# A fused transformer and state-space kernel on Trainium2: the first pair of attention heads worked by halves of 512 tokens, with unread transposes ahead

## The chip, the cores and the metric

The kernel runs on one core of a Trainium2 chip. The metric is the device time of one execution in microseconds, as the median of several runs. The core has five engines that work at the same time, each through its own queue in order: TensorE (PE in the profile) multiplies and turns matrices, VectorE (DVE) and ScalarE (ACT) work on elements, GpSimd (POOL) too, and SyncE (SP) starts transfers from memory. Semaphores order the engines among each other. PSUM, where TensorE writes, has eight banks of 128 partitions by 512 words. TensorE's clock has two levels, 1.2 and 2.4 GHz, and the profile has a column, PEclk, for the granted share of the higher one.

## The reference

Two batches of 1024 tokens with 256 features go through two layers: attention, a gated layer with quantised weights, a state-space scan and a gated sparse layer. Only the first, the attention, matters here:

```
x = layernorm(x_in)                       # 2 x 1024 x 256
q, k, v = x @ Wq.T, x @ Wk.T, x @ Wv.T    # 16 heads of 128
s = clip(q @ k.T / sqrt(128), -1024, 1024) + alibi + causal mask
x_out = x_in + softmax(s) @ v @ Wo.T
```

## The kernel before, in words

Attention is worked in 16 pairs of heads, eight of batch 0 and then eight of batch 1. Matrix operands are split into a high part (`_hi`) and a rest (`_lo`), and a product is three passes: high by high, high by rest, rest by high. ScalarE writes the high part while it copies a result out of PSUM, and VectorE subtracts it from the same bank to get the rest.

A pair has Q and K of two heads (four blocks `m` of 128 by 1024 in `qk_hi` and `qk_lo`), V (two halves `v0` and `v1` of 512 tokens), and 16 rows of scores: rows 0 to 7 for the first head and 8 to 15 for the second. Row `k` has 128 query tokens and, because of the causal mask, (k mod 8 + 1) x 128 columns. Each row passes from TensorE (`pe_scores`) to ScalarE (`copy`), GpSimd (`clip`), VectorE (`mask`, which adds the bias and takes the maximum), ScalarE (`exps`, which also sums), VectorE (`recip`) and GpSimd (`norm`). Normalised rows are turned on TensorE (`pe_transposes`), copied to high part and rest (`pts`, `pt_rest`), and multiplied with V (`pe_product`).

In the loop (`body`) the tuple `USES` is TensorE's order of the large blocks. Rows 8 to 15 of the pair itself come with the first half of the turnings and products; Q, K, rows 0 to 7 and `v0` of the next pair come with the second half. Every engine has its own hand-written order of the same work, in `body` too. Two pairs of PSUM banks take the large blocks in turn, `s_bank(pos)`; banks 4 and 5 take turned blocks and 6 and 7 the sums of the products.

Before the first `body` the kernel must do what the pair before would have done, and this is the start that the change touches. One transfer brings all of batch 0 (`tokens(0)`, L335), then the weights follow. VectorE makes statistics of eight tiles of 128 tokens (`dve_norm_stats`, L1446), GpSimd takes the power -0.5 of eight variances (`pool_norm`, L2171), VectorE normalises (`dve_norm_xn`, L1453), TensorE turns the tiles by halves of 512 tokens (`pe_norm`, L433), ScalarE and VectorE split them (`act_norm`, L958; `dve_norm_lo`, L1459). All four turned blocks must be there (`n_lo` 4, L597) before TensorE makes the four blocks of Q and K, 12 matmuls each over 1024 tokens (`pe_qk`, L467), in the two pairs of banks by turns, so that block 2 waits for block 0 to be split. Then come rows in the loop's order `LOAD_ROWS` (4, 6, 5, 1, 0, 2, 3), the turning of batch 1's tokens behind the fourth of them, the value product `v0` (`pe_v`, L480), and row 7. The first turning of the loop waits for batch 1's split (`n_lo` 8, L615) and for the normalised rows 0 to 3 (`norm_done`, L530).

In the loop's first passage `v1` stands in banks 2 and 3, and row 13 uses these next: it waits for the rest of `v1` (`v_rest`, L1503), which on VectorE stands behind the mask of row 12.

Of the kernel before, what the change touches and what calls it, by code (L numbers as in the profile page):

```python
# [8 lines left out]
F32 = mybir.dt.float32  # L9
# [31 lines left out]
def program(nc, x_in, slopes_in, wqk_in, wv_in, wo_in, wgu0_in, wp0_in, win_in, wx_in, wdt_in,  # L41
# [3 lines left out]
    with ctx:  # L45
# [186 lines left out]
        x_in_s, const_in = (sem("x_in0"), sem("x_in1")), sem("const_in")  # L232
# [75 lines left out]
        HALF = len(USES) // 2  # L308
        FIRST_S = 12
# [23 lines left out]
        def _(sp):  # L333
# [36 lines left out]
            tokens(0)  # L370
# [10 lines left out]
            sp.wait_ge(s_full, 4)  # L381
# [51 lines left out]
        def pe_norm(pe, n, xn, bank0=0):  # L433

            for half in range(2):
# [44 lines left out]
        def pe_v(pe, p, b, m, pos):  # L480

            pe.wait_ge(wv_lo_s, p + 1)
            for t in range(4):
                tok = (4 * m + t) * P
                cols = ps[:, s_bank(pos) + t // 2, (t % 2) * 2 * DH:(t % 2 + 1) * 2 * DH]
# [18 lines left out]
        def pe_scores(pe, k, pos):  # L504
            u, qt = k // 8, k % 8
            o, n, cuts = score_cols(qt)
            flat = ps[:, s_bank(pos):s_bank(pos) + 2, :].rearrange("p a n -> p (a n)")
# [57 lines left out]
        def pe_attention(pe):  # L565

            def use(p, b, nb, pos):
                name = USES[pos]
                if name == "v1":
                    pe_v(pe, p, b, 1, pos)  # L570
                elif name == "v0":
                    pe_v(pe, p + 1, nb, 0, pos)
                elif name == "out1":
                    pe_out(pe, p - 1, 1, pos)
                elif name == "out0":
                    pe_out(pe, p, 0, pos)
                elif name[0] == "q":
                    pe_qk(pe, p + 1, nb, int(name[2:]), pos)
                else:
                    pe_scores(pe, int(name[1:]), pos)  # L580
# [15 lines left out]
            pe_norm(pe, 0, a_xn)  # L596
            pe.wait_ge(n_lo, 4)  # L597
            for m in range(4):
                if m >= 2:
                    pe.wait_ge(s_read, m - 1)  # L600
                pe_qk(pe, 0, 0, m, m)
            pe.wait_ge(edge_zero, 2)
            for i, qt in enumerate(LOAD_ROWS[:7]):
                if i < 2:
                    pe.wait_ge(s_read, 3 + i)
                else:
                    pe.wait_ge(s_copied, i - 1)
                pe_scores(pe, qt, i)
                if i == 3:
                    pe_norm(pe, 1, a_xn1, 4)  # L610
            pe.wait_ge(s_copied, 6)
            pe_v(pe, 0, 0, 0, 7)
            pe.wait_ge(s_copied, 7)
            pe_scores(pe, LOAD_ROWS[7], 8)
# [343 lines left out]
        def act_norm(act, n, hi, bank0=0):  # L958
            for half in range(2):
# [5 lines left out]
        def act_attention(act):  # L965
# [37 lines left out]
            def copy(p, k, count, pos):  # L1003
# [3 lines left out]
                flat = ps[:, s_bank(pos):s_bank(pos) + 2, :].rearrange("p a n -> p (a n)")  # L1007
                nc.scalar.activation(prob[:, at:at + n], flat[:, o:o + n], ACT.Copy).then_inc(s_copied, 1)  # L1008

            def exps(p, k):  # L1010
                at, n = causal_row(k)
                act.wait_ge(masked, row_count(p, k, MASK_ROWS))
# [1365 lines left out]
```

## Time and profile before

| | |
|---|---|
| median of three runs | 1743.31 us (1742.61 to 1743.58) |
| profiled execution | 1743.74 us, span of the trace 1742.1 us |
| TensorE busy | 1645.9 us, 94% of the span |
| weight loads busy | 1361.7 us, 78% |
| VectorE, ScalarE, GpSimd busy | 1395.0, 1266.8, 760.1 us |
| mean granted clock of TensorE | 0.986 |

The busy shares are means over phases with different limits, so the rows below are of single stretches. The span starts a little after the execution does and ends before it; 1.6 us of the execution's time lie outside it. An idle time in brackets stands ahead of the instruction that follows it, with the engine, tile and line that ended it. The time of a matmul in a list includes a pipeline that overlaps with the next one; the cost of one in a series is the distance of the starts.

### The profile page before, as it was taken

The numbers are of one execution on the slowest core, as the hardware profiler recorded it, in microseconds if no ns is written. First come the engines' busy times: TensorE is split into PE (matmuls) and PEld (weight loads), VectorE is DVE, ScalarE is ACT, GpSimd is POOL, SyncE is SP. The second block draws the span as 40 slices with busy tenths as digits, with TensorE's granted clock in tenths as the row PEclk, the third lists the DMA queues.
The fourth block names the chain that finished last, engine by engine and source line by source line (L and its number), as shares of the span: only waits on it lengthen the run. The fifth ranks groups of instructions, "written<-read, shape, count | busy, mean of one in ns | idle before, by whom it ended". The sixth has DMA issues, their size and how long they took to land.

```text
span 1742.1 us, 31354 instructions
## 1 busy us (share of the span) xinstructions
PE 1645.9 (94%) x9536; PEld 1361.7 (78%) x9536; DVE 1395.0 (80%) x2315; ACT 1266.8 (73%) x2376; POOL 760.1 (44%) x715
## 2 busy tenths in 40 slices
PE   6899999999999999999997897879999899999998
PEld 4799889988998899988996787656557656557887
DVE  6787878887887778777876666888988788988997
ACT  3777777777777777777775553799996799994442
POOL 2544444444444454435442111039894079882000
PEclk9999999999999999999999999989999999999999
DMA  2000000000000000000000000022220032240000
GB/s 98 19 19 31 24 30 16 21 24 30 16 16 26 27 15 15 27 24 15 17 5 14 37 0 1 4 75 107 97 95 15 4 111 107 94 138 11 13 13 25
DMA packets 25089, 64.13 MB, mean 37 GB/s; under 512 B 2816, under 2 KB 8960, under 8 KB 24768
## 3 DMA queue, kind: packets, MB, share of 16 engines
q1 hardware_dynamic: 25024, 63.31, 10.7%
q8 instruction: 36, 0.59, 0.1%
q14 instruction: 29, 0.24, 0.0%
HBM read 60.94 MB, written 2.36 MB: 36 GB/s over the span
## 4 chain that ended last, share of the span: by engine, by line
PE 63%; POOL 18%; DVE 9%; issue 6%; ACT 2%; DMA 1%; POOLq 0%; DVEq 0%; SPq 0%; ACTq 0%
POOL m_h L2292 15%; PE ps L548 11%; PE ps L510 10%; PE ps L475 8%; PE ps L533 7%; PE ps L561 5%; PE ps L488 5%; PE ps L746 4%; PE ps L662 3%; PE ps L758 2%; PE ps L683 2%; PE ps L922 1%; POOL prob L2190 1%; PE ps L811 1%; POOL prob L2183 1%
## 5 line engine op out<-in xcount | busy, mean ns | idle before, releaser
L2292 POOL TENSOR_TENSOR m_h<-m_h,m_C 128x1024 f32<-128x1024 f32 x128 | 309.3, 2422 | 173.5 <-DVE m_h L2059 173.1
L2059 DVE TENSOR_TENSOR_SCAN m_h<-m_y,ps 128x1024 f32<-128x1024 f32 x128 | 291.1, 2283 | 44.4 <-PE ps L877 39.1
L2190 POOL TENSOR_SCALAR prob<-prob,rinv 128x128 f32<-128x128 f32 (+7 forms) x256 | 228.8, 900 | 211.3 <-DVE rinv L1533 204.9
L2183 POOL TENSOR_SCALAR prob<-prob 128x384 f32<-128x384 f32 (+7 forms) x256 | 186.9, 730 | 284.4 <-ACT prob L1008 275.9
L884 PE MATMUL ps<-m_h,ident 128*128 128x512 f32 x512 | 245.8, 603 | 10.7 <-POOL m_h L2292 10.7
L1499 DVE TENSOR_TENSOR pt_lo<-ps,pt_hi 128x512 fp32r<-128x512 f32 (+2 forms) x320 | 189.5, 604 | 79.5 <-ACT pt_hi L1021 77.7
L1492 DVE CUSTOM_DVE_ANT_0 prob<-prob,bias 128x640 f32<-128x640 f32 (+7 forms) x256 | 214.1, 854 | 10.0 <-issue 5.9
L1008 ACT ACTIVATE prob<-ps 128x384 f32<-128x384 f32 (+7 forms) x256 | 165.6, 652 | 68.4 <-PE ps L510 67.7
L1021 ACT ACTIVATE pt_hi<-ps 128x512 fp32r<-128x512 f32 (+2 forms) x320 | 163.0, 531 | 65.7 <-PE ps L533 63.7
L1359 ACT ACTIVATE m_u<-m_uT,m_bT 128x256 f32<-128x256 f32 x512 | 210.6, 495 | 0.1
L1014 ACT ACTIVATE prob<-prob,nmax 128x128 f32<-128x128 f32 (+7 forms) x256 | 198.0, 775 | 4.1 <-DVE nmax L1492 3.0
L877 PEld LDWEIGHTS ps<-ident,m_u 128*128 128x128 f32 x1024 | 121.1, 142 | 75.9 <-issue 59.5
L533 PE MATMUL ps<-ident,prob 128*128 128x128 f32 x1152 | 159.1, 274 | 8.8 <-POOL prob L2190 6.6
L533 PEld LDWEIGHTS ps<-ident,prob 128*128 128x128 f32 x1152 | 135.0, 141 | 30.5 <-issue 10.1
L884 PEld LDWEIGHTS ps<-m_h,ident 128*128 128x128 f32 x512 | 88.1, 192 | 79.0 <-issue 63.8
L510 PE MATMUL ps<-qk_hi 128*128 128x512 f32 (+2 forms) x384 | 143.2, 373 | 5.0 <-ACT prob L1008 2.1
L877 PE MATMUL ps<-ident,m_u 128*128 128x128 f32 x1024 | 135.4, 275 | 8.7 <-DVE m_uT L2047 5.0
L1365 ACT ACTIVATE m_y<-m_delta,negA 128x1024 f32<-128x1024 f32 x128 | 139.3, 1136 | 0.0
L510 PE MATMUL ps<-qk_hi,qk_lo 128*128 128x512 f32 (+2 forms) x384 | 131.5, 342 | 0.0
L510 PE MATMUL ps<-qk_lo,qk_hi 128*128 128x512 f32 (+2 forms) x384 | 131.0, 341 | 0.0
L548 PE MATMUL ps<-pt_hi,v_hi 128*128 128x512 f32 (+2 forms) x320 | 116.2, 363 | 0.0
L548 PE MATMUL ps<-pt_lo,v_hi 128*128 128x512 f32 (+2 forms) x320 | 115.6, 361 | 0.0
(244 smaller groups left out, 3949.6 us busy)
## 6 DMA issues: line engine op xcount, KB each, us to landing
m_C<-bc_dram SPq DMA_DIRECT2D x64, 512.0 KB, 3.6
wqk_raw<-wqk_in SPq DMA_DIRECT2D x16, 512.0 KB, 3.2
wv_raw<-wv_in SPq DMA_DIRECT2D x16, 256.0 KB, 2.6
wo_raw<-wo_in SPq DMA_DIRECT2D x16, 256.0 KB, 2.8
x<-x_in SPq DMA_DIRECT2D x2, 1024.0 KB, 7.0
q_raw<-wgu_in SPq DMA_DIRECT2D x8, 256.0 KB, 2.8
raw<-wgu_in SPq DMA_DIRECT2D x1, 2048.0 KB, 8.1
out<-x SPq DMA_DIRECT2D x8, 256.0 KB, 2.1
```

Source lines behind the costliest of these rows:

```text
L510: mm = nc.tensor.matmul(flat[:, o + lo_c:o + hi_c], (qk_hi, qk_lo)[a][:, 2 * u, qt * P:(qt + 1) * P], (qk_hi, qk_lo)[w][:, 2 * u + 1, lo_c ...
L533: mm = nc.tensor.transpose(ps[:, 4 + idx % 2, r * P:(r + 1) * P], prob[:, at:at + P], ident[:, :])
L548: mm = nc.tensor.matmul(ps[:, 6 + g, c0:BANK], (v_hi, v_lo)[w][:, j, u * DH:(u + 1) * DH], cols, start=(j == 0 and i == 0), stop=(j == 4 * ...
L877: mm = nc.tensor.transpose(ps[:, 4 + 2 * e + t // 4, (t % 4) * P:(t % 4 + 1) * P], m_uB[:, v % 2, t, e * P:(e + 1) * P], ident[:, :])
L884: mm = nc.tensor.matmul(ps[:, 2 * e + c, :], ident[:, :], m_h[:, 2 * (v % 2) + e, c * BANK:(c + 1) * BANK], start=begin, stop=end)
L1014: nc.scalar.activation(prob[:, at:at + n], prob[:, at:at + n], ACT.Exp, bias=nmax[:, k:k + 1], scale=-1.0, accum_out=rsum[:, k:k + 1]).the ...
L1359: nc.scalar.activation(m_uB[:, v % 2, t, :], m_uT[:, half, t, :], ACT.Copy, scale=m_bT[:, t, bass.ds(it * RING + v, 1)]).then_inc(ub_done, 1)
L1492: nc.vector.tensor_tensor_reduce(out=tile, in0=tile, in1=bias[:, k // 8, S - n:S], scale=-1.0, scalar=BIG, op0=ALU.add, op1=ALU.min, accum ...
L2059: nc.vector.tensor_tensor_scan(m_h[:, 2 * (v % 2) + e, :], m_da[:, 2 * (v % 2) + e, :], drive(e), 0.0, ALU.mult, ALU.add).then_inc(scan_do ...
L2183: nc.gpsimd.tensor_scalar(prob[:, at:at + n], prob[:, at:at + n], CLIP, -CLIP, ALU.min, ALU.max).then_inc(s_clipped, 1)
L2190: nc.gpsimd.tensor_scalar(prob[:, at:at + n], prob[:, at:at + n], rinv[:, k:k + 1], 1.0, ALU.mult, ALU.mult).then_inc(norm_done, 1)
L2292: nc.gpsimd.tensor_tensor(state, state, m_C[:, v, :], ALU.mult).then_inc(hc_done, 1)
```

## The change

The start before the first `body` is written anew; the loop is the same but for names of banks. Batch 0 comes in two transfers of 512 KB, and statistics, power, normalising, turning and splitting are done for each half. Q and K are made per half, each half block in a bank of its own: banks 0 to 3 for the first 512 tokens, 4 to 7 for the second. Rows come in the order 0 to 7, so rows 0 to 3, which need only the first half, are made between the half blocks of the second. `v0` comes after six rows instead of seven, and rows 6 and 7 after it, and batch 1's turning is cut in two halves, ahead of and behind row 6. TensorE begins with 28 transposes of the identity into bank 7, whose result nobody reads and which wait for nothing. `pe_qk_half` is the six matmuls of a half block into bank 4c + m, and `first_rows` is GpSimd's addition and power for four tiles. In the cut below, calls that follow one another stand on one line, `WARM` is 28, and each engine's removed lines are in the functions above.

```diff
-            tokens(0)
+            sp.dma_start(x[:, 0:4, :], x_in[0, 0:BANK]...).then_inc(x_first, 16)
+            sp.dma_start(x[:, 4:TILES, :], x_in[0, BANK:S]...).then_inc(x_in_s[0], 16)
...
-            sp.wait_ge(s_full, 4)
+            sp.wait_ge(s_full, 8)
             qk_weights(1)
...
@@ TensorE @@
+            for i in range(WARM):
+                nc.tensor.transpose(ps[:, 7, 0:P], ident[:, :], ident[:, :])
+            pe_norm(pe, 0, a_xn, 4, (0,))
+            pe.wait_ge(w_lo_s, 1)
+            pe.wait_ge(n_lo, 2)
+            for m in range(4):
+                pe_qk_half(pe, m, 0)
+                if m == 1:
+                    pe_norm(pe, 0, a_xn, 4, (1,))
+            pe.wait_ge(first_read, 2)
+            first_scores(0)
+            first_scores(1)
+            pe.wait_ge(n_lo, 4)
+            pe_qk_half(pe, 0, 1)
+            pe_qk_half(pe, 1, 1)
+            pe.wait_ge(first_read, 4)
+            first_scores(2)
+            first_scores(3)
+            pe_qk_half(pe, 2, 1)
+            pe_qk_half(pe, 3, 1)
+            pe.wait_ge(s_read, 2)
+            pe.wait_ge(s_copied, 2)
+            first_scores(4)
+            pe.wait_ge(s_copied, 4)
+            first_scores(5)
+            pe.wait_ge(s_read, 4)
+            pe_v(pe, 0, 0, 0, 6)
+            pe_norm(pe, 1, a_xn1, 4, (0,))
+            pe.wait_ge(s_copied, 5)
+            first_scores(6)
+            pe.wait_ge(n_lo, 6)
+            pe_norm(pe, 1, a_xn1, 2, (1,))
+            pe.wait_ge(s_copied, 6)
+            first_scores(7)
             pe.wait_ge(n_lo, 8)
             body(0, 0, 0, begin=True)
...
@@ ScalarE @@
+            act_norm(act, 0, a_xh[0], 4, (0,))
+            first_qk(0, 0)
+            first_qk(1, 0)
+            act_norm(act, 0, a_xh[0], 4, (1,))
+            first_qk(2, 0)
+            first_qk(3, 0)
+            first_copy(0); first_copy(1); first_qk(0, 1); first_qk(1, 1)
+            first_copy(2); first_exps(0); first_copy(3); first_exps(1)
+            first_qk(2, 1); first_qk(3, 1)
+            first_copy(4); first_exps(2); first_copy(5); first_exps(3)
+            act_norm(act, 1, a_xh[1], 4, (0,))
+            first_exps(4)
             act.wait_ge(v_full, 1)
...
+            first_copy(6)
+            act_norm(act, 1, a_xh[1], 2, (1,))
+            first_exps(5)
+            first_copy(7)
             split_qk(1)
+            first_exps(6)
...
@@ VectorE @@
+            dve.wait_ge(x_first, 16)
+            dve_norm_stats(dve, 0, 0, range(4))
             dve.wait_ge(x_in_s[0], 16)
+            dve_norm_stats(dve, 0, 0, range(4, TILES))
+            dve.wait_ge(first_rstd, 1)
+            for k in range(4): first_xn(k)
             qk_weights_rest(0)
+            dve_norm_lo(dve, 0, a_xl[0], a_xh[0], 4, (0,))
+            dve.wait_ge(n_rstd, 1)
+            for k in range(4, TILES): first_xn(k)
             dve.wait_ge(const_in, 48)
             dve.wait_ge(pool_const, 7)
+            first_bias(0); first_qk(0, 0)
             dve.wait_ge(x_in_s[1], 16)
+            dve_norm_stats(dve, 1, 1, range(4)); first_qk(1, 0)
+            dve_norm_lo(dve, 0, a_xl[0], a_xh[0], 4, (1,))
+            first_bias(1); first_qk(2, 0)
+            dve_norm_stats(dve, 1, 1, range(4, TILES)); first_qk(3, 0)
+            v_weights_rest(0)
+            first_mask(0); first_mask(1); first_qk(0, 1); first_qk(1, 1)
+            first_mask(2); recip(0, 0); first_qk(2, 1); recip(0, 1); first_mask(3)
+            first_qk(3, 1); dve_norm_xn(dve, 1, 1, a_xn1); recip(0, 2)
+            first_mask(4); recip(0, 3)
+            dve_norm_lo(dve, 1, a_xl[1], a_xh[1], 4, (0,))
+            first_mask(5); v_rest(0, 0, 6); recip(0, 4)
+            dve_norm_lo(dve, 1, a_xl[1], a_xh[1], 2, (1,))
+            first_mask(6); first_mask(7)
...
@@ GpSimd @@
+            first_rows(slice(0, 4), first_eps, first_rstd, 4)
+            first_rows(slice(4, TILES), n_eps, n_rstd, TILES)
+            first_clip(0); first_clip(1)
             pool_norm(pool, 1)
+            first_clip(2); first_clip(3); norm(0, 0); norm(0, 1)
+            first_clip(4); norm(0, 2); norm(0, 3)
+            first_clip(5); norm(0, 4); first_clip(6); first_clip(7)
```

## Rows read from the trace of the kernel before

**Rows 1.** Chain of waits, first 60 us: start, duration, engine, tile, line, instructions.

```profile
0.73 5.93 DMA x<-x_in
...
6.68 2.71 DVE stats L1448 x8
9.39 0.55 DVE mv L1451 x8
...
12.05 2.67 DVE prob L1456 x8
14.73 1.13 DVE wqk_lo L1513
...
18.31 13.95 PE ps L475 x48
...
42.50 3.16 PE ps L488 x24
...
54.82 1.24 DVE prob L1492
...
56.40 1.14 DVE v_lo L1505
```

**Rows 2.** Windows: stretch, length, busy time (instructions) per engine, clock, DMA share, GB/s.

```profile
57.60:920.00 862.40, 859.74 (x5450) 776.87 (x5451) 694.29 (x1511) 642.02 (x1299) 393.79 (x486) 1.00 0.07 21
```

**Rows 3.** Windows of one us early in the span; the last column is GB/s.

```profile
2.00:3.00 1.00, 0.00 (x0) 0.00 (x0) 0.00 (x0) 0.35 (x2) 0.86 (x1) 1.00 0.81 201
3.00:4.00 1.00, 0.00 (x0) 0.00 (x0) 0.00 (x0) 0.00 (x0) 0.99 (x1) 1.00 1.00 336
```

**Rows 4.** Timeline of TensorE in the start: start, duration, line, operands, count, idle before.

```profile
25.26 0.63 PE L475 MATMUL ps<-a_xh,wqk_hi 128*128 128x512 f32 x2
...
31.63 0.61 PE L475 MATMUL ps<-a_xl,wqk_hi 128*128 128x512 f32 x2
...
37.58 1.91 PE L440 MATMUL ps<-ident,a_xn 128*128 128x128 f32 x16
...
49.83 0.95 PE L533 MATMUL ps<-ident,prob 128*128 128x128 f32 x7 [2.80 <-POOL prob L2190]
...
57.59 0.50 PE L510 MATMUL ps<-qk_hi 128*128 128x512 f32 x1 [1.50 <-DVE v_lo L1505]
```

**Rows 5.** Windows of TensorE alone: stretch, length, busy (matmuls), granted clock, DMA.

```profile
18.50:23.50 5.00, 5.00 (x12) 1.00 0.00 2
932.20:935.50 3.30, 1.35 (x7) 1.00 0.00 0
936.50:938.50 2.00, 2.00 (x10) 0.50 0.00 0
1081.50:1085.50 4.00, 3.79 (x16) 0.50 0.02 4
1085.75:1086.50 0.75, 0.00 (x0) 1.00 0.00 0
1103.50:1109.00 5.50, 5.50 (x14) 0.50 0.00 1
```

**Rows 6.** One source line, GpSimd's power of four columns: min/median/max in ns.

```profile
L2281 POOL TENSOR_TENSOR rstd<-rstd,half_neg x4: 1036/1036/1037, 1575.0 to 1661.4; 128x4 f32<-128x4 f32 x4
```

**Rows 7.** Timeline of VectorE in the start.

```profile
15.78 2.48 DVE L1464 TENSOR_TENSOR a_xl<-ps,a_xh 128x512 fp32r<-128x512 f32 x4
...
43.80 1.36 DVE L1492 CUSTOM_DVE_ANT_0 prob<-prob,bias 128x768 f32<-128x768 f32 x1
...
50.98 1.23 DVE L1492 CUSTOM_DVE_ANT_0 prob<-prob,bias 128x1024 f32<-128x1024 f32 x1 [2.71 <-issue]
```

**Rows 8.** Timeline of ScalarE in the start.

```profile
47.30 1.01 ACT L1008 ACTIVATE prob<-ps 128x1024 f32<-128x1024 f32 x1
...
50.88 1.04 ACT L1014 ACTIVATE prob<-prob,nmax 128x896 f32<-128x896 f32 x1
```

**Rows 9.** Timeline of GpSimd in the start.

```profile
49.77 1.04 POOL L2183 TENSOR_SCALAR prob<-prob 128x1024 f32<-128x1024 f32 x1
```

More of the change, by code:

```diff
@@ L430, in _, with pe_norm @@
             sp.wait_ge(out_s, 16 * (B * TILES // 2))
-        def pe_norm(pe, n, xn, bank0=0):
-            for half in range(2):
+        def pe_norm(pe, n, xn, bank0=0, halves=range(2)):
+            for half in halves:
                 for k in range(KD):
@@ L478, in pe_qk, with pe_qk_half, pe_v @@
             mm.then_inc(s_full, 1)
-        def pe_v(pe, p, b, m, pos):
+        def pe_qk_half(pe, m, c):
+            u, kind = m // 2, m % 2
+            seq = [(a, w, k) for a, w in passes() for k in range(KD)]
+            for i, (a, w, k) in enumerate(seq):
+                mm = nc.tensor.matmul(ps[:, 4 * c + m, :], (wqk_hi, wqk_lo)[w][:, k, kind, u * DH:(u + 1) * DH],
+                                      (a_xh, a_xl)[a][0][:, k, c * BANK:(c + 1) * BANK],
+                                      start=(i == 0), stop=(i == len(seq) - 1))
+            mm.then_inc((first_full, s_full)[c], 1)
+        def pe_v(pe, p, b, m, bank):
             pe.wait_ge(wv_lo_s, p + 1)
@@ L955, in _, with act_norm @@
             pe_sparse(pe)
-        def act_norm(act, n, hi, bank0=0):
-            for half in range(2):
+        def act_norm(act, n, hi, bank0=0, halves=range(2)):
+            for half in halves:
                 for k in range(KD):
@@ L1001, in v, with first_qk, copy @@
                                      ACT.Copy).then_inc(v_split, 1)
-            def copy(p, k, count, pos):
+            def first_qk(m, c):
+                act.wait_ge((first_full, s_full)[c], (1, 2, 3, 4)[m] if c == 0 else (3, 4, 7, 8)[m])
+                nc.scalar.activation(qk_hi[:, m, c * BANK:(c + 1) * BANK], ps[:, 4 * c + m, :], ACT.Copy,
+                                     scale=SCALE if m % 2 == 0 else 1.0).then_inc((first_hi, hi_done)[c], 1)
+            def copy(p, k, count, bank):
                 at, n = causal_row(k)
@@ L1457, in dve_norm_xn, with dve_norm_lo @@
                                         ALU.subtract, ALU.mult).then_inc(n_xn, 1)
-        def dve_norm_lo(dve, n, lo, hi, bank0=0):
-            for half in range(2):
+        def dve_norm_lo(dve, n, lo, hi, bank0=0, halves=range(2)):
+            for half in halves:
                 for k in range(KD):
@@ L1737, in dve_attention @@
-            mask(0, MASK_ROWS[6])
-            v_rest(0, 0, 7)
+            dve_norm_stats(dve, 1, 1, range(4))
+            first_qk(1, 0)
+            dve_norm_lo(dve, 0, a_xl[0], a_xh[0], 4, (1,))
+            first_bias(1)
+            first_qk(2, 0)
+            dve_norm_stats(dve, 1, 1, range(4, TILES))
+            first_qk(3, 0)
+            v_weights_rest(0)
+            first_mask(0)
+            first_mask(1)
+            first_qk(0, 1)
+            first_qk(1, 1)
+            first_mask(2)
```

186 lines of the change are left out of this document (105 added, 81 removed).

## The prediction

> **What bounds the kernel now.** I read the windows view first. From 57.6 to 920 us, which is nearly all of the attention phase, TensorE is busy 859.74 of 862.40 us [rows 2]: there each pair of heads costs what TensorE needs, no other engine sets the pace, and the change leaves those pairs alone. So a TensorE that enters this stretch earlier by some time ends the kernel earlier by the same time, if it enters it in the same condition. I measure that entry by one instruction, the first block of row 13, which waits for the rest of the second value product: 57.59 us, after the last long stall of TensorE, 1.50 us [rows 4].
>
> Then the chain of waits up to that point [rows 1]. It has three parts. Until 18.31 us nothing is multiplied but turnings: x lands at 0.73 + 5.93 = 6.66 us, eight statistics, eight means, GpSimd's power, eight normalised tiles, the rest of the weights and the rest of the turned x follow one another. From 18.31 to 32.26 us TensorE makes all Q and K of 1024 tokens as one block of 48 matmuls. From there to 57.59 us the chain jumps between the engines, and the pair's turnings begin at 49.83 us after 2.80 us without work [rows 4].
>
> The block of 48 runs at two speeds: 12 matmuls in the 5 us after 18.5 us [rows 5], but 28 from 25.26 to 31.63 us and one pair more, 0.2275 us each [rows 4]. That is 1.2 against 2.4 GHz; the granted clock reads 1.00 in both, so here the durations tell the level and the column doesn't. The 18 matmuls from 18.31 to 25.26 us took 6.95 us, which is 14 at 0.43 and 4 at 0.23: it rose near 24.3 us, after some 6 us of matmuls without a pause.
>
> **The change, step by step.** I follow the queues of the new program in their written order, each instruction from the later of its operands and its predecessor.
>
> *Step 1, start of Q and K.* The first 512 KB of x are their own transfer. The queue moved 201 KB to 3 us and 336 KB in the next [rows 3], so half of x (524 KB) is through near 4.0 us; the whole (1.05 MB) is through near 5.5 and landed 1.2 later. Half then lands near 5.2. Four statistics 1.36 and four means 0.28 (halves of [rows 1]) reach 6.84. GpSimd adds the epsilon, 0.4 with its start, and raises four columns to a power; that took 1.04 us for this shape in a later phase [rows 6]: 8.3. VectorE works on the second four statistics until 8.5. Four normalised tiles 1.33, the weights' rest 1.13 [rows 1], two rests of turned x at 0.62 each [rows 7]: 12.2. Turning and copying fit beside the weights' rest, and the weights' own transfer, put back by one DMA issue, is hidden by the same instructions. Q and K start at 12.25 instead of 18.31: 6.05 us earlier. If the half landed with the whole, this would come 1.25 later; landing sooner helps nothing past 0.2, as the second four statistics end at 8.5 anyway.
>
> *Step 2, the clock.* 28 unread transposes, at 1.2 GHz some 0.21 us each, occupy TensorE from about 1 to at most 7 us. That transposes raise the clock the trace shows: 16 of them ran at a granted 0.50 from 1081.38 us and nothing else, and the column reads 1.00 from 1085.75 [rows 5]. So the clock rises here too. But after them only eight turnings, spaced by VectorE's 0.33 us, come before 12.25. After a sparse stretch like 932.2 to 935.5 us, 1.35 us of work, the clock stood at 0.50 [rows 5]. I take it that it has fallen again by 12.25, and that Q and K start at half rate. Working TensorE then stays low for some 6 us at the start, over 5.5 from 1103.5, 2.0 or little more around 936.5 [rows 5]; I take 4.4, near the middle, which costs half of it, 2.2 us. The ends are 0 (still high) and 3.1.
>
> The Trainium skill, "TensorE: Matmul & The Clock Gate", Part 4, says that transposes don't bring the array to its full clock as matmuls do. Rows 5 disagree with it, 0.50 to 1.00 behind 16 transposes. By the page the 28 would do nothing, and the sum would stay as it is, since mine gives them nothing at 12.25 either; it is the first rival below that would be excluded.
>
> *Step 3, TensorE up to the last half of Q and K.* Eight half products of six matmuls: 48 x 0.2275 = 10.92. Eight turnings, half of 1.91 [rows 4]: 0.96. Rows 0 to 3: 1408 columns by three passes at 0.2275 per 512: 1.88. With the 2.2 of step 2 this is 15.96 and ends at 28.2; the results reach ScalarE at 28.5. VectorE and ScalarE keep up: with two 0.62 rests, two biases, eight statistics of batch 1 and the value weights in between, VectorE releases the fourth bank near 23.2 and TensorE wants it near 24.2. That 1.0 us is the smallest margin. The copy of half a block, 0.5, and its rest, 0.62, end at 29.7.
>
> *Step 4, to the pair's start.* TensorE goes on with the value product at 29.7, 3.0 (3.16 with its start, [rows 1]), and four and four turnings: 33.7. VectorE meanwhile normalises eight tiles, 2.67, and masks row 4. ScalarE copies the turned halves to 34.5 (half of a 1024-column copy, 0.5 each [rows 8]); VectorE's rests end at 35.1, mask 5 at 36.2 (1.1: 1.23 for 1024 columns [rows 7], scaled and rounded up). ScalarE's exponent of row 4, 0.8, and the value copy, 1.0, end at 36.3; the value rest, 1.14 [rows 1], at 37.4; row 6's copy and two more turned halves end at 38.2, their rest at 38.8. The pair's turnings begin at 38.85 instead of 49.83, 11.0 earlier. Moving the value product ahead of rows 6 and 7 costs nothing here: row 7's copy, 40.1, is late behind exponent 5 on ScalarE, not behind TensorE.
>
> *Step 5, from there to row 13's block.* Copy 7 ends 40.1, its clip 1.04 [rows 9] 41.15, mask 7 1.23 at 42.4. ScalarE: next weights 1.0 to 41.15, exponent 6 1.04 [rows 8] to 42.2, two turned blocks 1.0, row 12's copy 0.65, exponent 7 1.15 to 45.0, second value copy 1.0 to 46.0. TensorE has finished that product at 44.1. VectorE: mask 12 1.24 [rows 1] to 46.3, a turned rest 0.34, the value rest 1.14: 47.8. So of the 11.0 about 1.2 is given back, since ScalarE arrives with three long instructions before the turned blocks. The "issue" pieces of the old chain come to 2.8% of its first 60 us, 1.7 us; I have carried about two thirds and add 0.5: row 13's block at 48.35 instead of 57.59, 9.2 us earlier.
>
> New DMA waits cost nothing: the next Q and K weights are fetched after the eighth full block near 28, and ScalarE wants them at 40.1. The six new semaphores and GpSimd's second pair of small instructions (0.25 and 1.04) lie beside VectorE's work.
>
> *Not shown by the trace.* Masks beside a busy GpSimd: one of 768 columns took 1.36 us [rows 7] where scaling gives 0.92; if masks 4 to 7 all met this, 1.4 us more, if none, 0.2 less. Handoffs: 0.5 less or 1.0 more. From 57.59 on I take a cost of zero; the 2.66 us in which TensorE isn't busy there bound what could be gained more, and rival two is what could be lost.
>
> **Sum.** The profiled execution took 1743.74 us, so 1743.74 - 9.2 = 1734.5; it lies 0.43 above the median of the runs shown, so the median becomes 1743.31 - 9.2 = 1734.1 us.
>
> **Rivals.**
> - *The clock stays high from the unread transposes on.* The 2.2 us of step 2 go: 1731.9. For it: 16 transposes raise it, and 28 end only two us before the first turnings. Against: the sparse stretch before 936.5. Chance 0.20.
> - *The head start is used up in the pair.* TensorE is early but ScalarE, VectorE and GpSimd bring the work of rows 5 to 7 with them into the first pair, and TensorE waits there for them. ScalarE is the tightest in step 5. If the exponents and masks of rows 8 to 15 all come late by the 5 or 6 us that mask 7, exponent 7 and the second value copy take together, 3 to 4 us remain: 1740. For it: step 5 already gives 1.2 back. Against: between 57.6 and 920 us ScalarE is busy 642 and VectorE 694 of 862 us [rows 2], so a lag is caught up. Chance 0.12.
> - *The clock stays low through the whole start* (the other side). Work cut in small pieces with waits between could keep TensorE at 1.2 GHz. From 12.25 to the pair's start it has 13.8 (step 3), rows 4 to 7 (3328 columns, 4.4), the value product 3.0 and 16 turnings 1.9: 23.1 us at full rate, 46.2 at half, so the pair starts at 58.5, 8.7 later than now, and its first blocks cost some 4 more: 1756. It decides from where half rate lasts: each us beyond my 4.4 costs half, so 9.2 are used up at about 23 us of low clock. Against: rows 5 and 1 show no low stretch of working TensorE beyond some 6 us. Chance 0.04.
>
> **How the numbers follow.** The forecast has 0.64. Its own ends: the clock's latest rise adds 0.9, a late half of x 1.25, masks and handoffs up to 2.4, of which I take about half together; on the other side handoffs and early rise subtract up to 2. So 1732 to 1737.5; with the first rival and the nearer part of the second the range is 1731 to 1738.5. About 0.2%, 3.5 us, is what a measurement can tell from no change. Faster by more than that: 0.64 + 0.20 and a fifth of the second rival, 0.86; within it: the rest of that rival, 0.10; slower: 0.04.
>
> **What would show it.** Step 1: the first Q and K matmul at 12 to 12.5 us. Step 2: pitch of those matmuls 0.43 us, then 0.23 from somewhere between 15 and 18.5; a pitch of 0.23 from the first proves the first rival. Step 3: the last half product near 28, TensorE without gaps from 12.25. Step 4: the pair's turnings near 39. Step 5: the first block of row 13 near 48.4, with VectorE's value rest as its releaser, and TensorE busy from there to the end of the phase as before. Gaps of several us in the first pair would make the prediction wrong, and so would a pair that starts after 46.

## The result and the profile after

The changed kernel takes 1735.67 us (six runs, 1734.78 to 1737.69) against 1743.44 us of the kernel before on the same chip (six runs): a ratio of 0.9955 with a 95% interval of 0.9944 to 0.9967. It is faster by 7.8 us; 9.2 were forecast. The profiled execution took 1736.06 us (span 1734.2) against 1743.74, 7.7 us less. Medians and ratios here and below are of executions in the fast state: one execution of e1_no_warm, 9312.8 us, was in the slow one and is left out.

The chain of waits of the kernel after up to row 13's block; columns as in [rows 1].

```profile
0.73 3.85 DMA x<-x_in
...
4.60 1.41 DVE stats L1507 x4
...
11.74 4.58 PE ps L492 x12
...
24.62 2.74 PE ps L492 x12
27.36 1.93 PE ps L527 x12
...
41.24 1.23 DVE prob L1570
...
44.16 1.50 DVE prob L1570
...
46.01 1.14 DVE v_lo L1583
...
47.19 2.29 PE ps L527 x6
```

Half of x lands at 0.73 + 3.85 = 4.58 us, and Q and K begin at 11.74 instead of 18.31. The first 12 of their matmuls take 4.58 us and the last 12 take 2.74: the same work, the first of it mostly at the lower speed. Row 13's block still waits for VectorE's value rest, as before.

The timeline of TensorE in the kernel after; columns as in [rows 4].

```profile
1.92 5.13 PE L617 MATMUL ps<-ident 128*128 128x128 f32 x28 [1.92 <-POOL half_neg L2417]
...
11.74 0.70 PE L492 MATMUL ps<-a_xh,wqk_hi 128*128 128x512 f32 x2 [1.77 <-DVE a_xl L1523]
...
38.12 0.98 PE L550 MATMUL ps<-ident,prob 128*128 128x128 f32 x7 [1.03 <-DVE a_xl L1523]
...
47.19 0.80 PE L527 MATMUL ps<-qk_hi 128*128 128x512 f32 x1 [2.35 <-DVE v_lo L1583]
...
56.85 0.70 PE L482 MATMUL ps<-a_xh,wqk_hi 128*128 128x512 f32 x2
```

And two later instructions of the kernel before, in its timeline of TensorE: the first matmul of the second pair's Q and K, and the first turning of the quantised layer behind the attention.

```profile
65.91 0.70 PE L475 MATMUL ps<-a_xh,wqk_hi 128*128 128x512 f32 x2
...
955.31 0.89 PE L641 MATMUL ps<-ident_bf,q_out 128*128 128x128 bf16 x13 [1.57 <-DVEq L280]
```

With these markers the gain can be followed through the kernel:

| marker (us) | before | after | earlier by |
|---|---|---|---|
| first Q and K matmul | 18.31 | 11.74 | 6.57 |
| the pair's first turning | 49.83 | 38.12 | 11.71 |
| row 13's first block | 57.59 | 47.19 | 10.40 |
| second pair's Q and K | 65.91 | 56.85 | 9.06 |
| first turning of the quantised layer | 955.31 | 946.61 | 8.70 |
| span | 1742.1 | 1734.2 | 7.9 |

So 11.7 us are ahead when the pair begins, 1.3 go before row 13, and 1.3 more between row 13 and the next pair. That second loss the prediction had at zero. From row 13 to 911 us TensorE is full as before [rows 2]. The windows view of the kernel after:

```profile
47.20:911.00 863.80, 861.14 (x5451) 778.24 (x5452) 694.37 (x1511) 642.05 (x1299) 393.90 (x486) 1.00 0.06 21
```

The loss of 1.3 us in a full TensorE shows in its clock. Windows of TensorE alone in the kernel after; columns as in [rows 5].

```profile
11.75:12.25 0.50, 0.50 (x2) 1.00 0.54 193
12.75:15.75 3.00, 3.00 (x8) 0.50 0.00 1
16.25:20.00 3.75, 3.75 (x23) 1.00 0.00 0
44.90:46.50 1.60, 0.00 (x0) 1.00 0.47 154
46.90:50.00 3.10, 2.81 (x10) 0.50 0.00 0
```

The clock is at 2.4 GHz when Q and K begin, falls to 1.2 GHz near 12.6 us, and is up again by 16.25. Later TensorE stands still for 2.35 us ahead of row 13; the clock reads 1.00 in that pause up to 46.5 us, but 0.50 from 46.9 to 50.0, so it falls inside the pause and row 13 starts at half speed. In the kernel before the pause was 1.50 us [rows 4] and the clock did not fall: from row 13 to the next pair's Q it took 65.91 - 57.59 = 8.32 us there, and 56.85 - 47.19 = 9.66 here.

### The profile page after: what moved, and what is told of

Same layout as the page of the kernel before. It is cut to its first block, busy times and chain, and to the rows that moved or that the text cites. A ratio compares the mean times of both kernels' runs of the same rounds, so it can differ in the third digit from the quotient of the medians.

```text
span 1734.2 us, 31419 instructions
## 1 busy us (share of the span) xinstructions
PE 1651.6 (95%) x9564; PEld 1368.0 (79%) x9564; DVE 1395.4 (80%) x2319; ACT 1266.7 (73%) x2380; POOL 761.7 (44%) x717
## 4 chain that ended last, share of the span: by engine, by line
PE 62%; POOL 18%; DVE 10%; issue 6%; ACT 2%; DMA 1%; POOLq 0%; DVEq 0%; SPq 0%; ACTq 0%
POOL m_h L2406 15%; PE ps L565 11%; PE ps L527 10%; PE ps L550 7%; PE ps L482 7%; PE ps L578 5%; PE ps L505 5%; PE ps L781 4%; PE ps L697 3%; PE ps L793 2%; PE ps L718 2%; POOL prob L2286 1%; PE ps L957 1%; DVE m_delta L2096 1%; POOL prob L2279 1%
## 5 line engine op out<-in xcount | busy, mean ns | idle before, releaser
L2279 POOL TENSOR_SCALAR prob<-prob 128x128 f32<-128x128 f32 (+7 forms) x256 | 188.2, 735 | 286.2 <-ACT prob L1048 277.7
L1570 DVE CUSTOM_DVE_ANT_0 prob<-prob,bias 128x128 f32<-128x128 f32 (+7 forms) x256 | 214.0, 854 | 7.8 <-POOL prob L2279 4.6
L1048 ACT ACTIVATE prob<-ps 128x128 f32<-128x128 f32 (+7 forms) x256 | 165.7, 652 | 67.3 <-PE ps L527 66.7
```

Of the source, the lines that this page charges most:

```text
L1570: nc.vector.tensor_tensor_reduce(out=tile, in0=tile, in1=bias[:, k // 8, S - n:S], scale=-1.0, scalar=BIG, op0=ALU.add, op1=ALU.min, accum ...
L2279: nc.gpsimd.tensor_scalar(prob[:, at:at + n], prob[:, at:at + n], CLIP, -CLIP, ALU.min, ALU.max).then_inc(s_clipped, 1)
```

## The experiments

Four markers of every kernel, from its timeline of TensorE: first Q and K matmul, pair's first turning, row 13's first block (in brackets the pause ahead of it), second pair's Q and K. Then the median of its runs and the ratio to the kernel before with its interval.

| kernel | Q and K | turning | row 13 | next Q and K | median | ratio |
|---|---|---|---|---|---|---|
| before | 18.31 | 49.83 | 57.59 (1.50) | 65.91 | 1743.44 | |
| after | 11.74 | 38.12 | 47.19 (2.35) | 56.85 | 1735.67 | 0.9955 (0.9944 to 0.9967) |
| e12_after_again | 11.69 | 38.08 | 47.17 (2.35) | 56.83 | 1736.20 | 0.9961 (0.9947 to 0.9974) |
| e1_no_warm | 12.16 | 38.85 | 47.93 (2.35) | 56.24 | 1736.25 | 0.9957 (0.9944 to 0.9970) |
| e2_hold | 11.71 | 36.57 | 45.65 (2.35) | 53.95 | 1735.96 | 0.9953 (0.9940 to 0.9966) |
| e3_v_first | 11.70 | 38.09 | 46.12 (1.31) | 55.54 | 1734.06 | 0.9943 (0.9930 to 0.9955) |
| e4_one_x | 14.13 | 40.29 | 49.36 (2.35) | 57.70 | 1737.06 | 0.9964 (0.9952 to 0.9977) |
| e5_fill | 11.73 | 38.11 | 47.19 (0.17) | 55.52 | 1733.83 | 0.9940 (0.9927 to 0.9954) |
| e6_v_late | 11.78 | 38.82 | 47.60 (1.56) | 55.92 | 1735.35 | 0.9950 (0.9936 to 0.9963) |
| e7_before_hold | 18.36 | 47.33 | 55.08 (1.49) | 63.40 | 1742.04 | 0.9991 (0.9982 to 1.0000) |
| e8_v_first_hold | 11.66 | 36.51 | 44.55 (1.31) | 53.97 | 1733.56 | 0.9938 (0.9924 to 0.9951) |
| e9_hold_fill | 11.74 | 36.57 | 45.65 (0.17) | 53.97 | 1734.21 | 0.9941 (0.9927 to 0.9955) |
| e10_last_fill | 11.65 | 36.48 | 45.55 (0.17) | 53.85 | 1732.23 | 0.9938 (0.9924 to 0.9951) |
| e11_rows_behind | 11.67 | 41.37 | 50.97 (2.59) | 62.04 | 1741.58 | 0.9978 (0.9968 to 0.9987) |

Most medians lie within 2 or 3 us of each other, and the intervals are about 4 us wide. So the markers, which repeat to 0.05 us (after and e12), decide on the parts, and the medians only on the whole.

### The unread transposes and the clock of the start

**None at all.**

```diff
-        WARM = 28
+        WARM = 0
```

> The changed kernel without its 28 unread transposes. Theory (they raise the clock, but it falls again near 12 us, before it is of use): Q and K start at 11.7 us as with them, at half rate from the first matmul and for 3 to 6 us, against 3.5 us of half rate in the changed kernel's trace; row 13's first block comes within 1.2 us of 47.2, and the time is that of the changed kernel within 1.5 us (1734.5 to 1737). Rival (they are worth the half rate that they avoid): Q and K stay at half rate 6 us longer than with them, the time is 3 us above the changed kernel, near 1738.5.

The timeline of TensorE in e1_no_warm:

```profile
12.16 1.19 PE L492 MATMUL ps<-a_xh,wqk_hi 128*128 128x512 f32 x2 [1.50 <-DVE a_xl L1523]
...
47.93 0.50 PE L527 MATMUL ps<-qk_hi 128*128 128x512 f32 x1 [2.35 <-DVE v_lo L1583]
```

Two matmuls take 1.19 us here and 0.70 in the kernel after: without the transposes Q and K start at 1.2 GHz. They start 0.42 later too, since the eight turnings ahead are slower as well (2.21 us against 1.74), and the pair begins 0.73 later. That is all that the 28 transposes give. In this profiled execution the same pause of 2.35 us was not followed by a low clock (next Q and K 8.31 us behind row 13), so it was even ahead of the kernel after from there; the medians can't be told apart.

**Enough to hold the clock.** 38 instead of 28, and 16 more behind the first turnings.

```diff
-        WARM = 28
+        WARM = 38
+        HOLD = 16
...
             pe_norm(pe, 0, a_xn, 4, (0,))
+            for i in range(HOLD):
+                nc.tensor.transpose(ps[:, 7, 0:P], ident[:, :], ident[:, :])
```

> 38 unread transposes instead of 28 at the head, and 16 more between the turning of the first half and the first Q and K product, so that TensorE has work up to that product. Theory: the clock is high at the first Q and K matmul and stays there; the eight half products and what lies between end some 1.7 us earlier (half of the 3.5 us at half rate), TensorE waits more often for the copies, row 13's block comes 0.8 to 1.7 us earlier than 47.2, the time is 1 to 1.7 us below the changed kernel. Rival (the copies and rests on ScalarE and VectorE set the pace behind the first block): the matmuls are faster but row 13's block stays within 0.4 us of 47.2 and the time within 0.5 us.

The timeline of TensorE in e2_hold:

```profile
1.93 6.75 PE L618 MATMUL ps<-ident 128*128 128x128 f32 x38 [1.93 <-POOL half_neg L2420]
...
12.24 0.63 PE L493 MATMUL ps<-a_xh,wqk_lo 128*128 128x512 f32 x2
...
45.65 0.50 PE L528 MATMUL ps<-qk_hi 128*128 128x512 f32 x1 [2.35 <-DVE v_lo L1586]
...
53.95 0.48 PE L483 MATMUL ps<-a_xh,wqk_hi 128*128 128x512 f32 x1
```

Every Q and K matmul is at 2.4 GHz, and the pair begins at 36.57 instead of 38.12. So the low clock that the changed kernel still has in its start costs 1.55 us at the pair, and transposes that nobody reads do raise and hold the clock. The Trainium skill, "TensorE: Matmul & The Clock Gate", Part 4, says that transposes don't count towards the array's full clock as matmuls do. This trace disagrees: behind 38 + 16 of them, with eight turnings between, the first matmuls run at full speed. By the next pair e2 is 2.90 us ahead of the kernel after, 1.55 of it from the start and the rest from a clock that did not fall ahead of row 13. The profiled execution shows it (1733.84 against 1736.06); the median of its five runs, 1735.96, does not.

**The kernel before with a held clock**, 80 unread transposes ahead of its first turnings and 26 behind them.

```diff
+            for i in range(80):
+                nc.tensor.transpose(ps[:, 7, 0:P], ident[:, :], ident[:, :])
             pe_norm(pe, 0, a_xn)
+            for i in range(26):
+                nc.tensor.transpose(ps[:, 7, 0:P], ident[:, :], ident[:, :])
```

> The kernel before with nothing but unread transposes added, 80 at the head and 26 ahead of the first Q and K block, so that TensorE has work up to it: the clock's part alone, without the halves. Theory: the first Q and K matmul stays at 18.3 us, the 48 take 11 instead of 14 us, row 13's block comes near 54.8 instead of 57.59, the time falls by 2 to 3 us to about 1741. Rival (the copies of whole blocks on ScalarE and VectorE take the place of the slow matmuls): the 48 matmuls take over 13 us with waits among them, the time within 1 us of the kernel before.

The timeline of TensorE in e7_before_hold:

```profile
18.36 0.50 PE L475 MATMUL ps<-a_xh,wqk_hi 128*128 128x512 f32 x1
...
55.08 0.50 PE L510 MATMUL ps<-qk_hi 128*128 128x512 f32 x1 [1.49 <-DVE v_lo L1509]
...
63.40 0.47 PE L475 MATMUL ps<-a_xh,wqk_hi 128*128 128x512 f32 x1
```

Row 13 comes 2.5 us earlier with nothing else changed. The total shows it less clearly: the eleven runs lie in two groups (six from 1740.89 to 1742.04, five from 1743.72 to 1744.16), and the interval of the ratio reaches 1.0000. If the clock is worth as much in the new order, no more than a quarter of the 10.4 us at row 13 could have come from it; the change itself takes 0.7 of that (e1), and the rest is the new order.

### The halves

**One transfer of x**, all else as in the change.

```diff
-            sp.dma_start(x[:, 0:4, :], ...).then_inc(x_first, 16)
-            sp.dma_start(x[:, 4:TILES, :], ...).then_inc(x_in_s[0], 16)
+            tokens(0)
...
-            dve.wait_ge(x_first, 16)
-            dve_norm_stats(dve, 0, 0, range(4))
             dve.wait_ge(x_in_s[0], 16)
+            dve_norm_stats(dve, 0, 0, range(4))
```

> The changed kernel with batch 0's tokens in one transfer of 1 MB again, all else by halves. Theory (the first half landed 2.1 us before the whole, at 4.58 us, and the chain to the first product hangs on it): the statistics begin at 6.66 us, the first product near 13.7 instead of 11.74, row 13's block 1.5 to 2.0 us later, the time 1.5 to 2.0 us above the changed kernel. Rival (from the first product on VectorE or TensorE has slack that absorbs it): first product later by 2 but row 13's block by under 0.7 us, time within 0.7 us.

The timeline of VectorE in e4_one_x, then of TensorE:

```profile
6.70 1.41 DVE L1506 BATCH_NORM_STATS2 stats<-x 128x6 f32<-128x256 f32 x4 [5.18 <-DMA x<-x_in]
```

```profile
10.33 2.29 PE L446 MATMUL ps<-ident,prob 128*128 128x128 f32 x8 [2.78 <-DVE prob L1559]
...
14.13 0.77 PE L491 MATMUL ps<-a_xh,wqk_hi 128*128 128x512 f32 x1 [1.50 <-DVE a_xl L1522]
...
49.36 0.50 PE L526 MATMUL ps<-qk_hi 128*128 128x512 f32 x1 [2.35 <-DVE v_lo L1582]
```

The statistics begin 2.10 us later (6.70 against 4.60) and nothing makes it good: Q and K are 2.39 later, the pair and row 13 both 2.17. The 0.29 on top of the 2.10 goes with the eight turnings: 2.78 us of rest lie between the unread transposes and them here, and they take 2.29 us, as in e1 without transposes (2.21), against 1.74 in the kernel after. Of the 6.57 us that Q and K gained, then, 2.10 are the transfer's and 0.42 the transposes' (e1); that leaves about 4.0 for having only half of the tiles ahead of them, a difference that no run shows by itself.

**Rows 0 to 3 behind the second half of Q and K**, not between its blocks.

```diff
-            first_scores(0)
-            first_scores(1)
             pe.wait_ge(n_lo, 4)
-            pe_qk_half(pe, 0, 1)
-            pe_qk_half(pe, 1, 1)
+            for m in range(4):
+                pe_qk_half(pe, m, 1)
             pe.wait_ge(first_read, 4)
-            first_scores(2)
-            first_scores(3)
-            pe_qk_half(pe, 2, 1)
-            pe_qk_half(pe, 3, 1)
+            for k in range(4):
+                first_scores(k)
...
-        FIRST_COUNT = (1, 2, 5, 6, 9, 10, 11, 12)
+        FIRST_COUNT = (5, 6, 7, 8, 9, 10, 11, 12)
```

ScalarE and VectorE take their copies and rests in the same new order; GpSimd's queue is as it was.

> The changed kernel with its half blocks, but rows 0 to 3 of the scores made behind all eight of them instead of between the second four, on TensorE, ScalarE and VectorE alike. Theory (the earlier start of the chain copy, clip, mask, exponent of these rows is where a good part of the head start of 6.6 us at the first product grows to 11.7 at the pair's turnings): the last half product ends near 25.4 us instead of 27.3, the turnings of the pair come 1 to 3 us later than 38.1, row 13's block 1 to 2.5 us later than 47.2, the time by 1 to 2 us. Rival (the halves of x, Q and K and the free banks make the gain, the order of the rows nothing): turnings and row 13's block within 0.6 us, time within 1 us of the changed kernel.

The timeline of TensorE in e11_rows_behind, then of VectorE and of GpSimd:

```profile
41.37 0.33 PE L550 MATMUL ps<-ident,prob 128*128 128x128 f32 x1 [1.82 <-DVE a_xl L1515]
...
50.97 0.79 PE L527 MATMUL ps<-qk_hi 128*128 128x512 f32 x1 [2.59 <-DVE v_lo L1575]
```

```profile
30.00 0.93 DVE L1562 CUSTOM_DVE_ANT_0 prob<-prob,bias 128x384 f32<-128x384 f32 x1 [2.28 <-issue]
...
31.59 3.36 DVE L1507 TENSOR_SCALAR a_xn<-x,mv,rstd 128x256 f32<-128x256 f32 x8
```

```profile
27.51 1.72 POOL L2261 TENSOR_TENSOR rstd<-rstd,half_neg 128x8 f32<-128x8 f32 x1
29.32 1.21 POOL L2269 TENSOR_SCALAR prob<-prob 128x384 f32<-128x384 f32 x2
```

TensorE ends the second half of Q and K earlier, at 25.2 instead of 27.2, and the pair still begins 3.25 us later and row 13 3.78. The reason is on the other engines: rows 0 to 3 reach them all at once, mask 2 stands 2.28 us behind GpSimd's power and clip, batch 1's tiles are normalised from 31.59 instead of 28.64, and the pair waits for the last rest of them. A part of the 2.28 is GpSimd's order, which has batch 1's power between the clips of rows 1 and 2 and was not changed with the rest. That the row order gives about 3 of the 5.1 us won between Q and K and the pair is shown for this order of GpSimd only. The profiled run is one of the longer of its runs (1742.88; three of ten took 1737.4 to 1737.6), and its clock was low from 50 to 57 us; the markers up to row 13 are not touched by that, the next pair's is.

**The value product behind row 7**, with ScalarE's copy and VectorE's rest of it.

```diff
-            pe.wait_ge(s_read, 4)
-            pe_v(pe, 0, 0, 0, 6)
...
             first_scores(7)
+            pe.wait_ge(s_read, 4)
+            pe_v(pe, 0, 0, 0, 6)
```

> The changed kernel with the first value product, its copy and its rest put back behind row 7. Theory (as predicted, its place costs and gains nothing, since row 7 is late on ScalarE and not on TensorE): the pair's turnings within 0.6 us of 38.1, row 13's block within 0.6 us of 47.2, time within 1 us. Rival (its place between the last rows is part of the gain): row 13's block 1.5 to 3 us later and the time by as much, near 1738.

The timeline of TensorE in e6_v_late:

```profile
47.60 0.50 PE L527 MATMUL ps<-qk_hi 128*128 128x512 f32 x1 [1.56 <-DVE v_lo L1583]
```

The pair begins 0.70 later and row 13 0.41. So the early value product is worth 0.4 us at row 13. The pause ahead of row 13 is shorter here (1.56) and no low clock follows it, so the next pair begins 0.93 earlier than in the changed kernel; against e5 below, whose clock stays high too, it begins 0.40 later.

### The pause ahead of row 13

**Filled.** 20 unread transposes into bank 0, once the copy that frees it is done.

```diff
+                    if begin and name == "s13":
+                        pe.wait_ge(s_copied, 9)
+                        for i in range(20):
+                            nc.tensor.transpose(ps[:, 0, 0:P], ident[:, :], ident[:, :])
```

> The changed kernel with 20 unread transposes more in the first pair, in the pause ahead of row 13's first block. Theory (the fall of the clock in that pause is what costs the 1.3 us between row 13's block, 10.4 us earlier than before, and the next Q block, 9.1 earlier): row 13's block stays near 47.2 us, the clock stays high behind it, the next Q block starts near 55.5 instead of 56.85, the time is about 1 us below the changed kernel. Rival (the engines behind, not the clock, give the time back): high clock, but the next Q block within 0.4 us of 56.85.

The timeline of TensorE in e5_fill:

```profile
11.73 1.19 PE L492 MATMUL ps<-a_xh,wqk_hi 128*128 128x512 f32 x2 [1.67 <-DVE a_xl L1527]
...
44.68 2.35 PE L608 MATMUL ps<-ident 128*128 128x128 f32 x20
...
47.19 0.50 PE L527 MATMUL ps<-qk_hi 128*128 128x512 f32 x1 [0.17 <-DVE v_lo L1587]
...
55.52 0.47 PE L482 MATMUL ps<-a_xh,wqk_hi 128*128 128x512 f32 x1
```

Row 13 comes at the same time to the hundredth, its matmul takes 0.50 instead of 0.80, and the next pair begins 8.33 us behind it instead of 9.66. The pause itself costs nothing that transposes could buy back; the 1.33 us are the low clock behind it. Why the clock falls in some profiles and not in others stays open: in e1, e2 and e4 a pause of the same 2.35 us left it high.

**The value rest first.** VectorE's rest of `v1` ahead of the mask of row 12.

```diff
+                if begin:
+                    v_rest(p, 1, s_bank(USES.index("v1")))
+                    pt_rest(p, 2)
+                    mask(p, 12)
```

> The changed kernel, with VectorE's rest of the second value product and the turned rest 2 ahead of the mask of row 12 in the first pair only. Theory (in the first pair TensorE waits 2.4 us for this rest, and its clock falls in that wait, which costs 1.3 us more behind it): the wait shrinks to about 1.2 us, row 13's block starts near 46.0, the clock stays high there, the next Q block comes 1.5 to 2.5 us earlier than 56.85, the time falls by as much, to about 1733.5. Rival (mask 12 only moves the wait): exponent 12 and the copies behind it on ScalarE come later, TensorE waits at row 8 or at the turnings instead, the next Q block within 0.5 us of 56.85 and the time unchanged.

The waits of TensorE in e3_v_first from 36 to 58 us: who waits for whom, us in total, times, longest.

```profile
PE ps L527 <- DVE v_lo L1583: 1.3, 1, 1.3
PE ps L550 <- DVE a_xl L1523: 1.0, 1, 1.0
PE ps L550 <- DVE edge_lo L1577: 0.9, 1, 0.9
```

Row 13 comes 1.07 earlier, and the last line is new: the turned block behind it, moved back on VectorE, is now late by 0.9. Of the 1.31 by which the next pair begins earlier, 1.33 is what a clock that stays high gives (e5), so the swap itself gives nothing. The next run shows this without the clock in between.

**Both**, the value rest first and the clock held in the start.

> Both mends in one: the value rest ahead of row 12's mask in the first pair, and unread transposes up to the first Q and K product. Theory (the two are independent: 1.5 us from the start's clock and 1.1 from the shorter pause): row 13's block near 44.5 us, the next Q block near 53.2, the time 1732.5 to 1733.5, below every kernel so far. Rival (one takes away what the other gives): next Q block not under 53.9 us, time not under 1734.

The timeline of TensorE in e8_v_first_hold:

```profile
47.55 0.33 PE L551 MATMUL ps<-ident,prob 128*128 128x128 f32 x1 [0.87 <-DVE edge_lo L1580]
...
53.97 0.47 PE L483 MATMUL ps<-a_xh,wqk_hi 128*128 128x512 f32 x1
```

Row 13 is 1.10 earlier than in e2, the next pair at the same time (53.97 against 53.95) and not near 53.2: what the shorter pause gives is lost again at the turned block behind it.

**Hold and fill** (e2 and e5 together).

> Unread transposes up to the first Q and K product and also in the first pair's pause ahead of row 13, with the order of the changed kernel otherwise. Theory (in the start only the clock is left to gain; moving the value rest ahead gave nothing of itself): row 13's block near 45.65 us, the next Q block near 53.95 as with the transposes ahead alone, but without depending on whether the clock falls in the pause; time 1733 to 1734, like the version with the value rest moved. Rival (the transposes in the pause hold up the blocks behind them): next Q block over 54.3 us.

The next pair begins at 53.97, as in e2, whose pause was not followed by a low clock: where the clock stays high, filling the pause gives nothing.

### The end of the attention, and the repeat

**The last pair filled too**: 43 unread transposes in four places of the last pair, besides those of e9.

```diff
+                    if last and pos in (12, 16):
+                        active({12: 6, 16: 3}[pos], free)
...
+                        if last and pos == 14:
+                            active(18, free)
...
+                    if last and name == "s14":
+                        active(16, free)
```

> The same and 43 unread transposes in the last pair, in its four pauses. Theory (one stretch more or less at half rate in the last pair makes the time from the first pair's next Q block to the first quantised turning 889.4 to 889.9 us or 890.2 to 890.7): TensorE keeps its full clock through the last pair, that time falls to 888.5 to 889.2 us, the total by about 1 us. Rival (the last pair waits for VectorE and GpSimd, not for matmuls): full clock, but that time stays at 889.4 or above; or the transposes delay the last pair and it grows.

Windows of TensorE alone in the last pair, of e9_hold_fill and then of e10_last_fill:

```profile
905.00:945.00 40.00, 32.14 (x196) 0.91 0.02 2
```

```profile
905.00:945.00 40.00, 34.66 (x238) 1.00 0.02 4
```

The clock stays at 2.4 GHz through the last pair, yet from the second pair's Q and K to the quantised layer it takes 889.78 us, against 889.51 in e9. So the low clock in the last pair shows no cost beyond the 1.3 us by which that time varies from kernel to kernel (889.4 to 890.7). TensorE is busy there for only 32 of 40 us, and its waits for the other engines can take up slower matmuls; that they do was not tested apart. The idea behind this run, that a full clock shortens the last pair, fell. Its median is the lowest of all, 1732.23, but its profiled execution gains after the attention (786.8 us against 789.4), where nothing was changed.

**The changed kernel again**, unaltered.

> The changed kernel once more, unaltered, with a second trace. Theory (what lies behind the first pair is the same work and only the places where the clock is low in the last pair and in the later phases move from run to run): first product 11.7 us, row 13's block 47.2 us, both within 0.6 us; from the next Q block of the first pair to the first quantised turning 889.4 to 890.7 us; median 1734.8 to 1736.5. Rival (its time is in part an effect of the code's place or of the first measurement): a median outside 1734 to 1737.

All markers repeat within 0.05 us, the fall of the clock ahead of row 13 among them, and the median is 1736.20.

**A faster version.** The five runs of e10 (1732.10 to 1733.47) and of e8 (1731.81 to 1734.33) all lie below the eleven of the changed kernel (1734.78 to 1739.25); the kernel before took 1743.41, 1744.67 and 1743.44 or 1744.36 on their chips. By medians e8, e9 and e10 take 1.5 to 4 us less than the changed kernel; which of the three is best can't be told.

## Why the prediction was right or wrong

*Step 1, start of Q and K: right in its order, the term for the transfer mis-sized.* Half of x took 3.85 us (5.2 - 0.73 = 4.5 forecast), and Q and K began at 11.74, not 12.25. That landing sooner would help nothing past 0.2 us was wrong: the second four statistics were not tied to 8.5 us but began as soon as the first four had ended, so nearly the whole came through. For a half that lands with the whole the sum had 12.25 + 1.25 = 13.5 us; e4 began at 14.13.

*Step 2, the clock: right, with a smaller cost.* The clock was high behind the transposes and fell, but only near 12.6 us, and Q and K ran low from there to about 16 instead of for 4.4 us from their start. In the profile of e5, whose start is the same, it had fallen before them, as forecast: their first two matmuls take 1.19 us there instead of 0.70. The pair begins at the same time all the same (38.11). The cost is 1.55 us (e2), 2.2 forecast. The first rival, a clock that stays high, is what e2 made; the changed kernel did not get it.

*Steps 3 and 4: right in the main.* By the starts of the matmuls the last half product ended at 27.20 (28.2 forecast), with no gap, and the pair began at 38.12 (38.85). The 1.0 us at the first place is what steps 1 and 2 were too high by, 0.51 and 0.65, less 0.17 by which the same work took longer than the 13.76 of the sum (13.93 at full clock in e2). Of it 0.27 was gone when the pair began; no run took that apart. The moved value product, put at nothing, gave 0.4 to 0.7 us (e6). What the order of the rows gives was never given a term of its own: it lay in the queues that I followed, and e11 puts it near 3 us.

*Step 5, to row 13: right in kind.* The pair gave back 11.71 - 10.40 = 1.31 us; 1.2 and a share of the added 0.5 were forecast. In the sum mask 12 waits for ScalarE alone, whose exponent 7 ends at 45.0. On the chip that exponent ended at 43.93, and VectorE, busy without a pause from mask 7 at 41.24 on, came free at the same time; mask 12 began at 44.16. What failed inside it is the length of that mask, 1.24 us in the sum and 1.50 on the chip. The timeline of VectorE in the kernel after, then of GpSimd:

```profile
31.69 0.81 DVE L1570 CUSTOM_DVE_ANT_0 prob<-prob,bias 128x640 f32<-128x640 f32 x1
...
44.16 1.50 DVE L1570 CUSTOM_DVE_ANT_0 prob<-prob,bias 128x640 f32<-128x640 f32 x1
```

```profile
31.98 1.64 POOL L2286 TENSOR_SCALAR prob<-prob,rinv 128x384 f32<-128x384 f32 x2 [2.04 <-DVE rinv L1611]
...
44.08 3.55 POOL L2286 TENSOR_SCALAR prob<-prob,rinv 128x768 f32<-128x768 f32 x3
```

GpSimd's normalising beside mask 12 (54.82, 1.24 us) in the kernel before, then in e3, and mask 12 in e3:

```profile
54.47 3.56 POOL L2190 TENSOR_SCALAR prob<-prob,rinv 128x768 f32<-128x768 f32 x3
```

```profile
44.05 3.00 POOL L2291 TENSOR_SCALAR prob<-prob,rinv 128x768 f32<-128x768 f32 x3
```

```profile
46.31 1.41 DVE L1570 CUSTOM_DVE_ANT_0 prob<-prob,bias 128x640 f32<-128x640 f32 x1
```

A mask of this shape takes 0.81 where it starts ahead of GpSimd's normalising, 1.24 where it starts 0.35 us behind it and 1.50 where it starts 0.08 us behind it. So mask 12 met three normalised rows in the kernel before too, and the 1.24 of the sum was already a lengthened mask; the new order only moved the two closer together. At both places the mask ends 0.81 us after a point 0.77 to 0.78 us behind the start of the normalising, as if it had waited that long. e3 supports it: mask 12 stands later there, the three normalised rows take 3.00 us instead of 3.55, and the mask, which now starts within the last of them, takes 1.41. The Trainium skill, "SBUF — State Buffer", section "SBUF: two separate sides", says that a VectorE instruction with two SBUF inputs and a GpSimd instruction that reads SBUF share one pair of ports by an exclusive lock, which the one that starts first holds for the whole instruction. The trace agrees with it at all three places, 0.81, 1.24 and 1.50 us.

The longer mask is 0.26 of the 0.85 us by which the pause ahead of row 13 grew. The other 0.59 is the start of mask 12, which came 0.68 us before TensorE ran out of work (44.84) instead of 1.27 (56.09).

*From 57.59 on: wrong.* "From 57.59 on I take a cost of zero" is the step that failed. I let the entry into the full stretch be earlier by so much "if it enters it in the same condition", and did not follow that condition: the clock at the entry. The pause grew from 1.50 to 2.35 us, some 3 us of work at 1.2 GHz followed, and 1.33 us were lost, as e5 shows. The longer pause already lay in my own times: the value product ends at 44.1 in step 5, the 1.9 us of products and turnings that follow it (42.95 to 44.84 on the chip) would end near 46.0, and row 13 stands at 47.8 to 48.35. That the clock then falls is not certain: of the five profiles with a pause of 2.35 us that nothing fills, it fell in two. Another 0.36 went in the last pair and 0.8 behind the attention. Those two are differences of single profiles: the same stretches vary by more than that between kernels that do not touch them (889.4 to 890.7 us and 785.4 to 789.5), so they are not put down to the change.

*The sum* came out near by luck, since two errors met: row 13 was 1.16 us earlier than forecast, and 2.5 were lost behind it, which makes 7.9 in the span instead of 9.2. The second rival, a head start used up in the pair, is excluded by 9.06 us of 10.40 still there at the next pair, and so is the third, a clock that stays low through the start.

## What to carry to other kernels

A start that feeds a full stretch is worth shortening nearly us for us as long as the clock is the same at the entry: in e5 the 10.40 us at row 13 are still 10.39 at the next pair. By halves it is won twice: the first engine begins when half of the data is there, and small rows laid between the second half's blocks keep the other engines fed. Follow the clock through every pause that the new order makes, not only through the start: here a pause grew by 0.85 us, and while shortening it gave nothing by the next pair (e8), the low clock behind it cost 1.33 us (e5). Unread work gave more when it reached up to the work that was to profit: 28 transposes gave 0.7 us, 54, of which 16 stand right ahead of Q and K, gave 2.3; number and place were not varied apart.

## What the runs showed of the hardware

Unread transposes of fp32 raise TensorE's clock and hold it (e2, e7). After the same pause of 2.35 us the clock was low in the profiles of the changed kernel and its repeat and high in those of e1, e2 and e4; behind 2.59 us (e11) it was low, and behind 1.50 and 1.56 (before, e6) high. The granted clock read 1.00 over e1's first matmuls, whose duration of 1.19 us for two shows 1.2 GHz: ahead of the first change that the trace records, durations tell the level and the column doesn't.
